# A second gather a round fetched row by row, by ScalarE, in two graph layers

## The chip, the cores and the metric

One core of one Trainium2 chip runs the whole program. The metric is the time of one execution in microseconds (us), the median of several; lower is better.

## The reference, cut to what matters

The input is x, 6250 nodes by 256 features, and 100000 edges (src, dst), sorted by dst. Each block normalizes x and adds its result back.

```python
h = jnp.maximum(_layernorm(x), 0.0)
# block 1: three SAGE layers, relu between them
deg = segment_sum(ones_like(src), dst); inv_deg = 1.0 / maximum(deg, 1.0)
def sage(h): 
    agg = segment_sum(h[src], dst, num_segments=6250)
    return h @ W_self + (agg * inv_deg[:, None]) @ W_neigh + b
x = x + sage2(relu(sage1(relu(sage0(h)))))
# block 2: a graph attention layer (gather, softmax by dst, sum), two batch norms, a feed-forward
```

The change touches the gather h[src] of the first two SAGE layers alone.

## The kernel before, in words

**Tiles and blocks.** The nodes are 49 tiles of 128. The edges are 196 blocks of 512; a block is four gathers of 128 rows of 256 words. In each SAGE layer the rows of a block land in one of seven slots of a ring in SBUF (slot = block mod 7). Since edges are sorted by dst, a tile of nodes needs about four blocks in a row, and a block is often shared by two tiles. TensorE multiplies one-hot matrices, which VectorE makes from dst (L946), with the rows of a block (L999) and so sums them by node; a slot is free when its block's last product is done.

**Engines in a SAGE layer.** GpSimd (POOL) issues the gathers as indirect DMAs, in order of the blocks (`gathers`, L789 to L807). ScalarE copies the tile's own rows for TensorE (`own_rows`, L1115), takes the transposed tile out of PSUM (`take_turned`, L1120), for which TensorE's products of the tile (L1020) wait, and applies the relu (L1136); after every eight tiles it stores the new rows to the table of the next layer (L1128, L1129). After tile 7 of layer 0 it also issues the loads of later weights (`late_setup_scalar`, L373 to L381), and VectorE builds tables for the attention (`batch_tables_vector`).

**SyncE's relay.** SyncE (SP) passes on both semaphores of the ring, in program order, one turn for each block (`relay`, L813 to L915): it frees the slot of a later block (`free`, L874) once TensorE has used what is in it, then waits until the turn's block has landed and announces it (`ready`, L878). A round is 28 turns, two halves of 14; seven rounds make a layer. In the first half round of layer 0 the slot freed is that of block n+7, after block n is announced; everywhere else it is that of block n+4, before block n is announced.

**One gather a round by hand.** In rounds 2 to 7 the fourth gather of the block at (half 0, n = 4) isn't issued by POOL. In the round before, SyncE has fetched its 128 rows one by one, with a DMA of 1 KB each, in 16 chunks of eight (`fetch_rows`, L830 to L836: eight indices are loaded into registers, then eight DMAs issued); at most turns from turn 7 on it issues one chunk. `place_rows` (L861) then copies the 128 rows to the ring with one DMA. The indices come from a list that SyncE prepares at the start (L816 to L828). POOL and SyncE count with `by_hand`, `hands_upto` and `landed_by_hand_slot`.

Of the kernel before, what the change touches and what calls it, by code (L numbers as in the profile page):

```python
# [39 lines left out]
LATE_T, EARLY_B = 4, 5  # L40
HAND_SLOT, HAND_J, HANDS_A_ROUND, HAND_ROWS = 4, 3, 1, 8


def gnn_kernel(nc, x, src, dst, sage_w, sage_b, Wq, bq, Wk, bk, Wv, bv, Wo, bo, W1, b1, W2, b2,
# [43 lines left out]
    dst16_dram = dram("dst16_dram", (1, EP), I16)  # L88
    hand_dram = dram("hand_dram", (NB, P), I32)

    with ExitStack() as ctx:  # L91
# [87 lines left out]
        o_hand = o_free + 5 * D + BJ * P + VS  # L179
        hand_rows = arena[:, o_hand:o_hand + HANDS_A_ROUND * D].rearrange("p (i d) -> p i d", d=D)  # L180
        assert o_hand + HANDS_A_ROUND * D <= o_se
        b_qkv = arena[:, o_proj:o_proj + 3 * D]
# [15 lines left out]
        HAND_CHUNKS = P // HAND_ROWS  # L198
        HAND_EVERY = 2 * BB // HANDS_A_ROUND
        HANDS = HANDS_A_ROUND * (NB // (2 * BB) - 1)  # L200
        o_list = o_hand + HANDS_A_ROUND * D
        hand_idx = arena[0:HAND_CHUNKS, o_list:o_list + HANDS * HAND_ROWS].bitcast(I32)
        assert o_list + HANDS * HAND_ROWS <= o_se
        s_node = sb("s_node", [P, NT, HEADS])
# [81 lines left out]
        walk_turned = sem("walk_turned")  # L286
        hand_in = [sem(f"hand_in{i}") for i in range(HANDS_A_ROUND)]
        hand_placed = sem("hand_placed")
# [29 lines left out]
        def apart(eng):  # L318

            eng.sem_inc(passed, 1)  # L320
# [441 lines left out]

        hand_regs = []
        IR = BB * BJ
# [8 lines left out]

        def by_hand(i2, half, n):

            return not (isinstance(i2, int) and i2 == 0) and half < HANDS_A_ROUND and n == HAND_SLOT

        def hands_upto(half, n):

            return min(half + (1 if n >= HAND_SLOT else 0), HANDS_A_ROUND)  # L780

        def landed_by_hand_slot(i2, half, n):
# [4 lines left out]
            return i2 * (16 * (2 * PER * BJ - HANDS_A_ROUND)) + (filled + 16 * (HANDS_A_ROUND - hands_upto(half, n)))  # L787
# [25 lines left out]
        def relay(sp, w):  # L813

            table_words = tables[w].rearrange("(o n) d -> o (n d)", o=1)
            if w == 0:  # L816
                for half in range(2):
                    load_indices(sp, half, half)
                sp.sem_inc(W["slots_free"], SLOTS)
                sp.wait_ge(walk_made, WALKED + 1)  # L820
                for h in range(2):
                    sp.dma_start(hand_dram[h * HB:(h + 1) * HB, :], raw_hand[:, h, :]).then_inc(edges_in, 16)
                sp.wait_ge(edges_in, 16 * (EDGE_DMAS + 2))
                first = 2 * BB + HAND_SLOT
                sp.dma_start(hand_idx.rearrange("c (g i) -> c g i", i=HAND_ROWS),
                             hand_dram[first:first + (HANDS - 1) * HAND_EVERY + 1:HAND_EVERY, :].rearrange("g (c i) -> c g i", i=HAND_ROWS)
                             ).then_inc(edges_in, 16)
                sp.wait_ge(edges_in, 16 * (EDGE_DMAS + 3))  # L828

            def fetch_rows(g, buffer, c):  # L830
                at = bass.ds(g * HAND_ROWS, HAND_ROWS)
                sp.load(hand_regs, hand_idx[c:c + 1, at])
                for r in range(HAND_ROWS):
                    row = sp.snap(hand_regs[r], min_val=0, max_val=(NP - 1) * D)
                    p = c * HAND_ROWS + r
                    sp.dma_start(hand_rows[p:p + 1, buffer, :], table_words[:, bass.ds(row, D)]).then_inc(hand_in[buffer], 16)  # L836

            def fetch(i2, half, n):

                first_round = isinstance(i2, int) and i2 == 0  # L840
                if isinstance(i2, int) and i2 == HALF - 1 and not (HANDS_A_ROUND == 2 and half == 0):
                    return
                if HANDS_A_ROUND == 2:
                    if first_round and half == 0:
                        return
                    turns, turn, g, buffer = list(range(BB)), n, (i2 * 2 - 1) + half, half
                else:
                    turns, turn, g, buffer = list(range(SLOTS, 2 * BB)), half * BB + n, i2, 0
                if turn not in turns:
                    return  # L850
                k = turns.index(turn)
                for c in range(k * HAND_CHUNKS // len(turns), (k + 1) * HAND_CHUNKS // len(turns)):
                    if c == 0 and first_round:
                        if w == 0:
                            sp.wait_ge(stored0, 16 * len(ln_groups))
                        else:
                            sp.wait_ge(W["stored"], since("stored", w, 0))
                            sp.wait_ge(last_stored[w - 1], LAST_STORES)
                    fetch_rows(g, buffer, c)

            def place_rows(i2, half, n):  # L861

                if HANDS_A_ROUND == 2:
                    if n != 0 or isinstance(i2, int) and i2 == 0:
                        return
                    before, buffer = (i2 - 1) + w * (HALF - 1), 1 - half
                else:
                    if half or n != 0 or isinstance(i2, int) and i2 == 0:
                        return
                    before, buffer = (i2 - 1) + w * (HALF - 1), 0  # L870
                sp.wait_ge(hand_in[buffer], (before + 1) * (16 * P))
                sp.dma_start(ring[:, HAND_SLOT * BJ + HAND_J, 0:D], hand_rows[:, buffer, :]).then_inc(hand_placed, 16)

# [4 lines left out]
            def ready(i, s, i2, half, n):  # L878
                if s == HAND_SLOT:
                    sp.wait_ge(landed[s], landed_by_hand_slot(i2, half, n) + w * (TOTAL["landed"] - 16 * HANDS))  # L880
                    if by_hand(i2, half, n):
                        apart(sp)
                        placed = w * HANDS + hands_upto(half, n) - HANDS_A_ROUND
                        sp.wait_ge(hand_placed, i2 * (16 * HANDS_A_ROUND) + 16 * placed)
                else:
# [223 lines left out]
        def sage_scalar(act, l):  # L1109
# [7 lines left out]
            def take_turned(t):  # L1117
                act.wait_ge(W["turned"], since("turned", l, t + 1))
                wait(act, W["out_done"], since("out_done", l, t))
                act.activation(lhs[:], tp, ACT.Copy).then_inc(W["lhs_made"], 1)  # L1120

            def store(t, n=1):
                act.wait_ge(W["h_made"], since("h_made", l, t + n))
# [44 lines left out]
            if l < 2:  # L1168
# [8 lines left out]
                with act.Fori(NT - 1 - GS, NT - 2) as t:  # L1177
                    step(t)
                store(NT - 1 - GS, GS - 1)
                step(NT - 2)  # L1180
                store(NT - 2)
                step(NT - 1)
                store(NT - 1)
# [983 lines left out]
        @block.scalar  # L2167
        def _(act):
            edges_scalar(act)
            norm_rows_scalar(act)  # L2170
# [56 lines left out]
```

## Time and profile before

| | us |
|---|---|
| median of 3 runs (lowest, highest) | 4295.82 (4293.27, 4297.07) |
| the profiled execution, its own time | 4291.09 |
| its span, first to last instruction | 4289.3 |
| POOL busy, all gathers | 3001.7 |
| TensorE busy | 3232.5 |
| ScalarE busy | 488.5 |

Busy time counts neither register work nor the issuing of DMAs on SyncE and ScalarE; these are seen in the views by line (SPq, ACTq). A timeline's row has the start, the time and the number of instructions it merges, and in brackets the engine's idle time before it and what ended that; several DMAs in one row are merged across the gaps between them.

### The profile page before, as it was taken

The page shows a single profiled execution, that of the slowest core. Times are in us where ns is not written, and L with a number is a line of the kernel's source. Part 1 is how long each engine was busy: PE and PEld are TensorE (multiplying, and loading weights), DVE is VectorE, ACT ScalarE, POOL GpSimd, SP SyncE. Part 2 cuts the span into 40 slices and gives each one's busy share as a digit, 9 for nine tenths or more (in the row PEclk, how much of TensorE's full clock was granted, in tenths as well). Part 3 has the DMA queues.
Part 4 walks back from the last instruction along what each step waited for, and adds up shares of the span by engine and source line. Part 5 has one row for each costly group of instructions (what it writes and reads, how often), then busy time and mean ns, then how long its engine had stood idle before and what let it go on. Part 6 is the DMA issues. An engine that isn't in the chain of part 4 may idle for free. (4 is left out here: it accounts for less than half of the span.)

```text
span 4289.3 us, 82655 instructions
## 1 busy us (share of the span) xinstructions
PE 3232.5 (75%) x13726; PEld 2343.7 (55%) x13729; DVE 2148.0 (50%) x6079; ACT 488.5 (11%) x1111; POOL 3001.7 (70%) x3136
## 2 busy tenths in 40 slices
PE   3777777777777677777787888787777777777798
PEld 2555555555555555555555665565655555555544
DVE  5343333333333333333454555555577777777733
ACT  4000000000000000000010101111111111111122
POOL 5677777777777777777777777776777777777200
PEclk9889888988898988888999999999788889897999
DMA  6354334334344344344444444445655555554311
GB/s 205 103 149 127 116 119 127 122 111 139 108 126 127 107 127 126 107 127 124 130 144 138 144 140 138 143 140 158 159 147 161 143 160 147 157 148 138 127 59 60
DMA packets 291381, 565.95 MB, mean 132 GB/s; under 512 B 107153, under 2 KB 183452, under 8 KB 286170
## 3 DMA queue, kind: packets, MB, share of 16 engines
q0 software_dynamic: 149472, 411.01, 33.1%
q10 hardware_dynamic: 70180, 89.46, 6.3%
q1 hardware_dynamic: 71510, 63.42, 4.8%
q14 instruction: 186, 1.52, 0.1%
q8 instruction: 33, 0.54, 0.0%
HBM read 486.11 MB, written 73.55 MB: 130 GB/s over the span
## 5 line engine op out<-in xcount | busy, mean ns | idle before, releaser
L801 POOL DMA_INDIRECT arena<-h_table,idx_v x2274 | 2158.7, 949 | 728.9 <-issue 666.6
L999 PE MATMUL banks<-arena 128*128 x5856 | 1539.7, 419 | 648.9 <-SPq L892 522.5
L999 PEld LDWEIGHTS banks<-arena 128*128 128x128 f32 x5856 | 1168.3, 207 | 986.3 <-issue 800.8
L946 DVE TENSOR_SCALAR arena<-iota_t,dst_e 128x128 f32<-128x128 f32 x2928 | 846.2, 310 | 807.3 <-PE banks L999 580.7
L1382 POOL DMA_INDIRECT arena<-vs_table,idx_v x764 | 762.7, 998 | 232.8 <-issue 226.7
L1600 PE MATMUL banks<-arena 128*128 x1952 | 519.5, 416 | 52.9 <-DVE arena L1944 52.7
L1600 PEld LDWEIGHTS banks<-arena 128*128 128x128 f32 x1952 | 366.7, 199 | 193.1 <-issue 121.4
L1052 DVE TENSOR_SCALAR small<-banks 128x1 f32<-128x1 f32 x147 | 23.2, 158 | 642.7 <-PE banks L1001 642.7
L1120 ACT ACTIVATE lhs<-banks 128x512 f32<-128x512 f32 x147 | 87.8, 597 | 2086.8 <-PE banks L1011 2086.6
L1020 PE MATMUL banks<-arena,lhs 128*128 128x256 f32 x1176 | 313.9, 413 | 5.8 <-ACT lhs L1120 0.2
L1944 DVE SCALAR_TENSOR_TENSOR arena<-iota_n,tile_base,dst_e 128x256 f32<-128x256 f32 x488 | 224.3, 482 | 117.6 <-PE banks L1600 116.9
L1020 PEld LDWEIGHTS banks<-arena,lhs 128*128 128x128 f32 x1176 | 224.2, 201 | 92.4 <-ACT lhs L1120 62.3
L1939 DVE TENSOR_TENSOR arena<-arena,banks (+1 forms) x196 | 238.9, 1219 | 31.7 <-issue 24.8
L934 DVE TENSOR_SCALAR iota_t<-iota_n,tile_base 128x128 f32<-128x128 f32 x147 | 46.0, 313 | 152.5 <-issue 152.5
L1011 PE MATMUL banks<-ident,tiles 128*128 128x128 f32 x294 | 67.1, 313 | 71.6 <-DVE tiles L1057 71.6
L1017 PE MATMUL banks<-arena,ones_row 1*128 1x256 f32 x294 | 109.6, 454 | 0.0
L1229 PE MATMUL banks<-arena 128*128 128x512 f32 x196 | 92.2, 593 | 2.2 <-DVE arena L1262 2.2
L1011 PEld LDWEIGHTS banks<-ident,tiles 128*128 128x128 f32 x294 | 35.0, 152 | 99.3 <-DVE tiles L1057 99.3
L2072 PE MATMUL banks<-arena 128*128 (+2 forms) x208 | 86.2, 568 | 1.1 <-DVE arena L2027 1.1
L2082 PE MATMUL banks<-arena 128*128 128x512 f32 (+1 forms) x208 | 86.4, 568 | 0.2 <-DVE arena L2036 0.2
L1115 ACT ACTIVATE tiles<-arena 128x256 f32 (+1 forms) x147 | 61.2, 416 | 201.1 <-issue 193.2
L1725 ACT ACTIVATE arena<-banks 128x272 f32<-128x272 f32 x62 | 24.5, 396 | 511.6 <-PE banks L1602 511.3
(264 smaller groups left out, 2447.9 us busy)
## 6 DMA issues: line engine op xcount, KB each, us to landing
arena<-h_table SPq DMA_DIRECT2D x2304, 1.0 KB
arena<-h_table,idx_v POOLq DMA_INDIRECT x2274
arena<-dst_dram SPq DMA_DIRECT2D x14, 1792.0 KB
arena<-vs_table,idx_v POOLq DMA_INDIRECT x764
h_table<-arena ACTq DMA_DIRECT2D x11, 1024.0 KB, 3.9
h_early<-arena ACTq DMA_DIRECT2D x10, 1024.0 KB
vs_table<-arena ACTq DMA_DIRECT2D x49, 132.0 KB
x_dram<-arena ACTq DMA_DIRECT2D x49, 128.0 KB
```

The source lines that it names most:

```text
L801: pool.indirect_dma_start(ring[0:edges_at, s * BJ + j, 0:width], None, table, bass.IndirectOffsetOnAxis(idx_v[0:edges_at, half, n * BJ + j ...
L946: dve.tensor_scalar(onehot[:, j, :], iota_t[:], dst_e[:, bass.ds(b * BJ + j, 1)], None, ALU.is_equal).then_inc(W["onehot_made"], 1)
L999: pe.matmul(agg[:, 0:D + 1], onehot[:, j, :], ring[:, (b % SLOTS) * BJ + j, 0:D + 1], start=False, stop=False).then_inc(W["onehot_used"], 1)
L1011: last = pe.transpose(tp[:, k, :], mean[:, k * P:(k + 1) * P], ident[:])
L1017: pe.matmul(dense[:, 0:D], ones_row[:], b_sage[0:1, l, :], start=True, stop=False)
L1020: last = pe.matmul(dense[:, 0:D], lhs[:, k, :], w_sage[:, l, k, :], start=False, stop=k == 2 * KD - 1)
L1120: act.activation(lhs[:], tp, ACT.Copy).then_inc(W["lhs_made"], 1)
L1229: pe.matmul(qk_ps, lhs_q[:, k, :], w_qkv[:, k, 0:2 * D], start=k == 0, stop=k == KD - 1)
L1382: pool.indirect_dma_start(v_ring[:, at, 0:VS], None, table, bass.IndirectOffsetOnAxis(idx_v[:, half, s * BJ + j:s * BJ + j + 1], 0)).then_ ...
L1600: pe.matmul(agg[:, 0:RW], onehot_v[:, j, :], v_ring[:, (b - (k - k % 2) * BB) * BJ + j, :], start=False, stop=False).then_inc(G["a_used"], 1)
L1939: dve.tensor_tensor(v, v, w.broadcast_to([P, BJ, HEADS, C]), ALU.mult).then_inc(G["rows_ready"], 1)
L1944: dve.scalar_tensor_tensor(onehot_v[:, j:j + 2, :], nodes_twice, tile_base[:, bass.ds(t, 1)], ends_of(b * BJ + j), ALU.add, ALU.is_equal). ...
```

## The change

In the first two SAGE layers (w < 2) a second gather a round, the fourth of the block at (half 1, n = 5), is no longer issued by POOL. ScalarE fetches its rows: in each of the first 40 tiles of a layer, between `own_rows` and `take_turned`, it loads 24 indices into registers and issues 24 DMAs of one row each, from the table in DRAM to a new buffer in DRAM (`tile_rows_dram`). Before it begins, it waits for the rows of the tile before to have landed. SyncE copies 128 rows of that buffer into the ring with one DMA, four turns ahead of the block. 40 tiles fetch 960 rows a layer, of which 768 are used. The list of indices needs two more small DMAs at the start. SyncE's own rows stay, but in the first round of layer 0 their 16 chunks begin at turn 14 and not at turn 7. In the last layer ScalarE fetches nothing.

```diff
+HAND_J, HAND_ROWS, TILE_ROWS = 3, 8, 24
+HAND_OF_SYNC, HAND_OF_SCALAR = (0, 4), (1, 5)
...
+        def hands_in(w):
+            return (HAND_OF_SYNC, HAND_OF_SCALAR) if w < 2 else (HAND_OF_SYNC,)
+        def by_hand(w, i2, half, n):
+            return not (isinstance(i2, int) and i2 == 0) and (half, n) in hands_in(w)
...
-                        for j in range(HAND_J if by_hand(i2, half, n) else BJ):
+                        for j in range(HAND_J if by_hand(w, i2, half, n) else BJ):
...
+                sp.dma_start(tile_idx[:, 0:HANDS * P].rearrange("a (g p) -> a g p", p=P),
+                             blocks_of(*HAND_OF_SCALAR).rearrange("(a g) p -> a g p", a=1)).then_inc(edges_in, 16)
+                rest = NT * TILE_ROWS - HANDS * P
+                sp.dma_start(tile_idx[:, HANDS * P:],
+                             hand_dram[0:4, :].rearrange("(a g) p -> a (g p)", a=1)[:, 0:rest]).then_inc(edges_in, 16)
+                sp.wait_ge(edges_in, 16 * (EDGE_DMAS + 5))
...
             def fetch(i2, half, n):
-                    turns, turn, g, buffer = list(range(SLOTS, 2 * BB)), half * BB + n, i2, 0
+                from_turn = BB if w == 0 and first_round else SLOTS
+                turn, turns = half * BB + n - from_turn, 2 * BB - from_turn
...
             def place_rows(i2, half, n):
+                if (half, n + AHEAD) == HAND_OF_SCALAR and w < 2:
+                    tile_rows_before = w * min(NT, 5 * GS)
+                    sp.wait_ge(tile_rows_in, i2 * (16 * TILES_A_HAND * TILE_ROWS) + tile_rows_before * (16 * TILE_ROWS))
+                    apart(sp)
+                    rows = tile_rows_dram[bass.ds(i2 * P - P, P), :]
+                    sp.dma_start(ring[:, HAND_OF_SCALAR[1] % SLOTS * BJ + HAND_J, 0:D], rows).then_inc(hand_placed, 16)
...
+            def fetch_rows(t):
+                if isinstance(t, int) and t == 0:
+                    table_stored(act, l)
+                    if l == 0:
+                        act.wait_ge(edges_in, 16 * (EDGE_DMAS + 5))
+                wait(act, tile_rows_in, (t + TILES_BEFORE) * (16 * TILE_ROWS))
+                apart(act)
+                act.load(tile_regs, tile_idx[:, bass.ds(t * TILE_ROWS, TILE_ROWS)])
+                for r in range(TILE_ROWS):
+                    row = act.snap(tile_regs[r], min_val=0, max_val=(NP - 1) * D)
+                    act.dma_start(tile_rows_dram[bass.ds(t * TILE_ROWS + r, 1), :], table_words[:, bass.ds(row, D)]).then_inc(tile_rows_in, 16)
...
-            def step(t):
+            def step(t, fetches=True):
                 own_rows(t)
+                if fetches:
+                    fetch_rows(t)
                 take_turned(t)
```

The last nine tiles of a layer call `step(t, False)`.

## Rows read from the trace of the kernel before

**Rows 1.** The page, busy time of each engine.

```profile
PE 3232.5 (75%) x13726; PEld 2343.7 (55%) x13729; DVE 2148.0 (50%) x6079; ACT 488.5 (11%) x1111; POOL 3001.7 (70%) x3136
```

**Rows 2.** Waits of POOL: who it waited for, us in total, times, longest.

```profile
POOL arena L801 <- issue: 676.1, 2218, 0.3
...
POOL arena L801 <- SPq L876: 62.6, 88, 27.5
```

**Rows 3.** Timeline of POOL in layer 0: start us, us, what, idle before.

```profile
68.62 0.94 POOL L801 DMA_INDIRECT arena<-h_table,idx_v  x1 [27.47 <-SPq L876]
...
83.64 0.96 POOL L801 DMA_INDIRECT arena<-h_table,idx_v  x1 [0.30 <-issue]
...
122.48 0.95 POOL L801 DMA_INDIRECT arena<-h_table,idx_v  x1 [0.30 <-issue]
132.32 0.94 POOL L801 DMA_INDIRECT arena<-h_table,idx_v  x1 [8.90 <-SPq L876]
...
232.74 0.96 POOL L801 DMA_INDIRECT arena<-h_table,idx_v  x1 [0.30 <-issue]
...
252.82 0.94 POOL L801 DMA_INDIRECT arena<-h_table,idx_v  x1 [0.30 <-issue]
```

**Rows 4.** Timeline of ScalarE at tiles 0 and 8 of layer 0.

```profile
76.01 0.40 ACT L1115 ACTIVATE tiles<-arena 128x256 f32<-128x256 f32 x1
77.72 0.60 ACT L1120 ACTIVATE lhs<-banks 128x512 f32<-128x512 f32 x1 [1.30 <-PE banks L1011]
...
80.78 0.41 ACT L1115 ACTIVATE tiles<-arena 128x256 f32 x1
...
213.33 2.52 ACTq L376 DMA_DIRECT2D h_early<-zeros  x2
...
236.36 0.42 ACT L1115 ACTIVATE tiles<-arena 128x256 f32 x1 [23.93 <-issue]
238.76 0.60 ACT L1120 ACTIVATE lhs<-banks 128x512 f32<-128x512 f32 x1 [1.98 <-PE banks L1011]
```

**Rows 5.** Timeline of TensorE in layer 0; eight L999 are one block.

```profile
64.08 3.56 PE L999 MATMUL banks<-arena 128*128 x8 [24.18 <-SPq L892]
...
80.31 1.90 PE L999 MATMUL banks<-arena 128*128 x8
...
105.38 3.39 PE L999 MATMUL banks<-arena 128*128 x8 [4.96 <-SPq L892]
...
225.29 11.91 PE L999 MATMUL banks<-arena 128*128 x40 [13.27 <-DVE arena L946]
...
241.35 7.22 PE L999 MATMUL banks<-arena 128*128 x32
```

**Rows 6.** SyncE's row transfers: by line (ns min/median/max), and one chunk in the timeline.

```profile
L832 SPq TENSOR_LOAD <-arena x288: 519/532/2167, 100.5 to 2832.6; - x144
...
L836 SPq DMA_DIRECT2D arena<-h_table x2304: 237/237/1197, 101.7 to 2836.3; - x192
...
395.14 3.22 SPq L836 DMA_DIRECT2D arena<-h_table  x8
```

**Rows 7.** By line: ScalarE's 128-row store of the last layer.

```profile
L1125 ACTq DMA_DIRECT2D x_dram<-arena x49: 347/350/1107, 2044.6 to 2984.7; - x49
L1125 ACTq FUSED_REGOPS  x44: 46/46/46, 2108.8 to 2966.5; - x44
L1125 ACTq MOVE x_dram<-arena x44: 29/29/29, 2108.9 to 2966.5; - x44
```

**Rows 8.** Waits of ScalarE in layer 1, 1060 to 1960 us.

```profile
ACT lhs L1120 <- PE banks L1011: 698.6, 45, 20.8
```

**Rows 9.** Waits of SyncE, 60 to 140 us.

```profile
SPq L889 <- ACT arena L650: 6.5, 1, 6.5
```

**Rows 10.** Timeline of all engines, 690.4 to 691.6 us.

```profile
690.54 1.07 SPq L836 DMA_DIRECT2D arena<-h_table  x3
690.62 0.35 ACTq L1128 DMA_DIRECT2D h_early<-arena  x1
```

More of the change, by code:

```diff
@@ L40 @@
 LATE_T, EARLY_B = 4, 5
-HAND_SLOT, HAND_J, HANDS_A_ROUND, HAND_ROWS = 4, 3, 1, 8
+HAND_J, HAND_ROWS, TILE_ROWS = 3, 8, 24
+HAND_OF_SYNC, HAND_OF_SCALAR = (0, 4), (1, 5)
 def gnn_kernel(nc, x, src, dst, sage_w, sage_b, Wq, bq, Wk, bk, Wv, bv, Wo, bo, W1, b1, W2, b2,
@@ L89, in gnn_kernel @@
     hand_dram = dram("hand_dram", (NB, P), I32)
+    tile_rows_dram = dram("tile_rows_dram", (NT * TILE_ROWS, D))
     with ExitStack() as ctx:
@@ L179, in gnn_kernel @@
         o_hand = o_free + 5 * D + BJ * P + VS
-        hand_rows = arena[:, o_hand:o_hand + HANDS_A_ROUND * D].rearrange("p (i d) -> p i d", d=D)
-        assert o_hand + HANDS_A_ROUND * D <= o_se
+        hand_rows = arena[:, o_hand:o_hand + D]
         b_qkv = arena[:, o_proj:o_proj + 3 * D]
@@ L198, in gnn_kernel @@
         HAND_CHUNKS = P // HAND_ROWS
-        HAND_EVERY = 2 * BB // HANDS_A_ROUND
-        HANDS = HANDS_A_ROUND * (NB // (2 * BB) - 1)
-        o_list = o_hand + HANDS_A_ROUND * D
+        HANDS = NB // (2 * BB) - 1
+        o_list = o_hand + D
         hand_idx = arena[0:HAND_CHUNKS, o_list:o_list + HANDS * HAND_ROWS].bitcast(I32)
-        assert o_list + HANDS * HAND_ROWS <= o_se
+        o_tile_list = o_list + HANDS * HAND_ROWS
+        tile_idx = arena[0:1, o_tile_list:o_tile_list + NT * TILE_ROWS].bitcast(I32)
+        assert o_tile_list + NT * TILE_ROWS <= o_se and HANDS * P <= NT * TILE_ROWS <= (HANDS + 4) * P and TILE_ROWS % 4 == 0 and HAND_ROWS % 4 == 0
         s_node = sb("s_node", [P, NT, HEADS])
@@ L286, in gnn_kernel @@
         walk_turned = sem("walk_turned")
-        hand_in = [sem(f"hand_in{i}") for i in range(HANDS_A_ROUND)]
+        hand_in = sem("hand_in")
+        tile_rows_in = sem("tile_rows_in")
         hand_placed = sem("hand_placed")
@@ L761, in since, with table_stored @@
             return v + w * TOTAL[name]
-        hand_regs = []
+        hand_regs, tile_regs = [], []
+        TILES_A_HAND = 6
+        assert TILES_A_HAND * TILE_ROWS >= P and TILES_A_HAND * HANDS <= 5 * GS
+        def table_stored(eng, w):
+            if w == 0:
+                eng.wait_ge(stored0, 16 * len(ln_groups))
+            else:
+                eng.wait_ge(W["stored"], since("stored", w, 0))
+                eng.wait_ge(last_stored[w - 1], LAST_STORES)
         IR = BB * BJ
@@ L772, in load_indices, with landed_by_hand_slot @@
             eng.dma_start(idx_v[:, half, :], src_e[:, bass.ds(i * IR, IR)]).then_inc(idx_in[half], 16)
[L774 to L782, printed above, removed]
+        def hands_in(w):
+            return (HAND_OF_SYNC, HAND_OF_SCALAR) if w < 2 else (HAND_OF_SYNC,)
+        def by_hand(w, i2, half, n):
+            return not (isinstance(i2, int) and i2 == 0) and (half, n) in hands_in(w)
+        HAND_SLOTS = {n % SLOTS: (half, n) for half, n in (HAND_OF_SYNC, HAND_OF_SCALAR)}
+        assert len(HAND_SLOTS) == 2 and min(HAND_SLOTS) >= LATE
+        def landed_by_hand_slot(w, i2, half, n):
             filled = 16 * BJ * (half * PER + n // SLOTS + 1)
@@ L786, in landed_by_hand_slot @@
                 return filled
-            return i2 * (16 * (2 * PER * BJ - HANDS_A_ROUND)) + (filled + 16 * (HANDS_A_ROUND - hands_upto(half, n)))
+            if HAND_SLOTS[n % SLOTS] not in hands_in(w):
+                return i2 * (32 * PER * BJ) + filled
+            still_due = 0 if (half, n) >= HAND_SLOTS[n % SLOTS] else 16
+            return i2 * (16 * (2 * PER * BJ - 1)) + (filled + still_due)
         def gathers(pool, w, width, may_fill):
@@ L823, in relay, with blocks_of, fetch_rows @@
                 sp.wait_ge(edges_in, 16 * (EDGE_DMAS + 2))
-                first = 2 * BB + HAND_SLOT
+                def blocks_of(half, n):
+                    first = 2 * BB + half * BB + n
+                    return hand_dram[first:NB:2 * BB, :]
                 sp.dma_start(hand_idx.rearrange("c (g i) -> c g i", i=HAND_ROWS),
[L826 to L832, printed above, removed]
+                             blocks_of(*HAND_OF_SYNC).rearrange("g (c i) -> c g i", i=HAND_ROWS)).then_inc(edges_in, 16)
+                sp.dma_start(tile_idx[:, 0:HANDS * P].rearrange("a (g p) -> a g p", p=P),
[4 more added lines that the diff above has]
+                sp.wait_ge(edges_in, 16 * (EDGE_DMAS + 5))
+            def fetch_rows(g, c):
+                sp.load(hand_regs, hand_idx[c:c + 1, bass.ds(g * HAND_ROWS, HAND_ROWS)])
                 for r in range(HAND_ROWS):
@@ L835, in fetch_rows @@
                     p = c * HAND_ROWS + r
-                    sp.dma_start(hand_rows[p:p + 1, buffer, :], table_words[:, bass.ds(row, D)]).then_inc(hand_in[buffer], 16)
+                    sp.dma_start(hand_rows[p:p + 1, :], table_words[:, bass.ds(row, D)]).then_inc(hand_in, 16)
             def fetch(i2, half, n):
                 first_round = isinstance(i2, int) and i2 == 0
-                if isinstance(i2, int) and i2 == HALF - 1 and not (HANDS_A_ROUND == 2 and half == 0):
+                if isinstance(i2, int) and i2 == HALF - 1:
@@ L842, in fetch @@
                     return
[L843 to L847, printed above, removed]
-                    turns, turn, g, buffer = list(range(SLOTS, 2 * BB)), half * BB + n, i2, 0
-                if turn not in turns:
+                from_turn = BB if w == 0 and first_round else SLOTS
+                turn, turns = half * BB + n - from_turn, 2 * BB - from_turn
@@ L850, in fetch @@
+                if turn < 0:
                     return
-                k = turns.index(turn)
-                for c in range(k * HAND_CHUNKS // len(turns), (k + 1) * HAND_CHUNKS // len(turns)):
+                for c in range(turn * HAND_CHUNKS // turns, (turn + 1) * HAND_CHUNKS // turns):
                     if c == 0 and first_round:
[L854 to L859, printed above, removed]
@@ L861, in place_rows @@
-            def place_rows(i2, half, n):
[L863 to L872, printed above, removed]
+                        table_stored(sp, w)
@@ new lines, in fetch @@
+                    fetch_rows(i2, c)
+            def place_rows(i2, half, n):
+                if isinstance(i2, int) and i2 == 0:
+                    return
+                if (half, n + AHEAD) == HAND_OF_SYNC:
+                    sp.wait_ge(hand_in, i2 * (16 * P) + w * HANDS * (16 * P))
+                    sp.dma_start(ring[:, HAND_OF_SYNC[1] % SLOTS * BJ + HAND_J, 0:D], hand_rows).then_inc(hand_placed, 16)
+                if (half, n + AHEAD) == HAND_OF_SCALAR and w < 2:
[4 more added lines that the diff above has]
+                    sp.dma_start(ring[:, HAND_OF_SCALAR[1] % SLOTS * BJ + HAND_J, 0:D], rows).then_inc(hand_placed, 16)
@@ L878, in ready @@
             def ready(i, s, i2, half, n):
-                if s == HAND_SLOT:
-                    sp.wait_ge(landed[s], landed_by_hand_slot(i2, half, n) + w * (TOTAL["landed"] - 16 * HANDS))
-                    if by_hand(i2, half, n):
+                if s in HAND_SLOTS:
+                    sp.wait_ge(landed[s], landed_by_hand_slot(w, i2, half, n) + w * (TOTAL["landed"] - 16 * HANDS))
+                    if by_hand(w, i2, half, n):
                         apart(sp)
-                        placed = w * HANDS + hands_upto(half, n) - HANDS_A_ROUND
-                        sp.wait_ge(hand_placed, i2 * (16 * HANDS_A_ROUND) + 16 * placed)
+                        sp.wait_ge(hand_placed, i2 * (16 * len(hands_in(w))) + (2 * w * HANDS - (1 if (half, n) == HAND_OF_SYNC and w < 2 else 0)) * 16)
                 else:
@@ L1120, in take_turned @@
                 act.activation(lhs[:], tp, ACT.Copy).then_inc(W["lhs_made"], 1)
+            table_words = tables[l].rearrange("(o n) d -> o (n d)", o=1)
+            TILES_BEFORE = l * 5 * GS
+            def fetch_rows(t):
[9 more added lines that the diff above has]
+                    act.dma_start(tile_rows_dram[bass.ds(t * TILE_ROWS + r, 1), :], table_words[:, bass.ds(row, D)]).then_inc(tile_rows_in, 16)
             def store(t, n=1):
@@ L1177, in sage_scalar @@
                 with act.Fori(NT - 1 - GS, NT - 2) as t:
-                    step(t)
+                    step(t, False)
                 store(NT - 1 - GS, GS - 1)
-                step(NT - 2)
+                step(NT - 2, False)
                 store(NT - 2)
-                step(NT - 1)
+                step(NT - 1, False)
                 store(NT - 1)
@@ L2168, in _ @@
         def _(act):
+            tile_regs.extend(act.alloc_register(f"tile_row{r}") for r in range(TILE_ROWS))
             edges_scalar(act)
```

## The prediction

> **What bounds the kernel now.** I read the page first. GpSimd (POOL) issues gathers through the three gather layers; its busy share of 70% looks unspectacular beside TensorE's 75% [rows 1], so the share alone doesn't settle it. The waits do: in 2218 cases POOL's idle time before a gather is "issue", 676.1 us in all, 0.30 us each, which is its own instruction cost; on a slot freed by SyncE it waits 62.6 us in 88 cases [rows 2], and 27.47 of those are the start of layer 0 and 8.90 one gap at 132.32 [rows 3]; most of the other 86 are the normal 0.30. From 232.74 to 252.82 there are 16 gathers [rows 3]: 1.255 us each, 0.95 busy and 0.30 issue. So POOL's cadence is the clock of the gather layers, and any other engine costs something only where its lateness eats the ring of seven slots and POOL stands. Such places are few: the start and tile 8 of layer 0. There I read the timelines of POOL, ScalarE and TensorE [rows 3 to 5], then the prices of issues [rows 6, 7].
>
> **Gathers removed.** In each of two layers, rounds 2 to 7 lose one gather: 12 x 1.25 = **15.0 us** off POOL's path. Nothing replaces them on POOL.
>
> **SyncE's first rows half a round later.** In the first round SyncE frees slot n+7 in lock-step: it may announce block n+1 only when TensorE has used block n. From turn 8 the present kernel puts a chunk of eight rows into every turn: 0.53 us for the register load and 3.22 us for the eight issues [rows 6], some 3.9 us with what lies between. TensorE then waits 4.96 us before the block at 105.38, and the next ones are the same; this is what ends in POOL's gap of 8.90 us [rows 3, 5]. Moved to turn 14, the chunks fall where freeing runs four blocks ahead. I take the gap as gone: 8.90 - 0.30 = **8.6 us** gained. But 16 chunks now go into 14 turns instead of 21. One chunk and one turn's own work take about the 5.0 us that POOL needs for a block, and two turns carry a second chunk, so SyncE enters the second round 2 x 3.9, about 8 us late. The ring takes some of it: at tile 8, where VectorE builds tables and TensorE stands 13.27 us, the slot that POOL needs at 232.74 is freed after the first of the five blocks begun at 225.29 [rows 3, 5], near 228.6; with 0.98 us from the end of a use to the next gather (67.64 to 68.62 at the start [rows 3, 5]) 3.2 us are spare. Loss: 8 - 3.2 = **4.8 us** (bounds 0, if all is caught up before tile 8, and 8).
>
> The three list transfers in place of one are issued where SyncE then waits 6.5 us for ScalarE's normalized rows [rows 9], so I cost them at nothing. Without that cover they would cost two more issues, some 1 us.
>
> **ScalarE's 24 rows a tile.** No row of this trace has a one-row transfer of ScalarE. The nearest: SyncE's row takes 0.237 us of issue, and eight of them 3.22 us, so 0.42 us from row to row with its register work [rows 6]. ScalarE's own 128-row store with two computed addresses takes 0.350 us, with 0.046 and 0.029 us of register work, which is 0.06 to 0.07 from start to start for each [rows 7]. Lower bound: ScalarE is quicker in proportion, 0.34 us a row. Upper: 0.350 plus SyncE's 0.18 between issues plus 0.13 for the second address, 0.66 us. I take 0.42 us at tile 0, whose destination is fixed, and 0.48 us in the loop; it is a row like SyncE's with part of one more address. With 1.1 us for loading 24 registers (eight take 0.53 [rows 6]) a fetch is 11.2 us at tile 0 and 12.6 us later (9.3 to 17 by the bounds).
>
> They are issued between ScalarE's copy of its own rows (L1115) and its take of the turned tile (L1120). What hides them: ScalarE waits 15.5 us per tile there, 698.6 us in 45 cases [rows 8]. A tile at POOL's pace is 772 x 1.25 / 49 = 19.7 us; ScalarE's round would be 12.6 plus 3.1 (77.72 to 80.78 [rows 4]) plus some 0.3, about 16 us. In steady state the fetch is therefore free. It isn't at two places.
>
> Tile 0 of layer 0: the seven blocks of the ring are there already, ScalarE waits only 1.30 us, and the take at 77.72 would come at 76.1 (just behind the start of L1115) + 11.2 = 87.3: 9.6 us later. Behind it stand TensorE's products of tile 0, then block 3, shared by tiles 0 and 1, whose slot POOL needs at 83.64; its use ends at 82.21 [rows 3 to 5], so 0.4 us are spare. After long idle TensorE's first eight matmuls took 3.56 us against 1.90 [rows 5]; I add 1.5. Loss: 9.6 + 1.5 - 0.4 = **10.7 us**. At 0.34 us a row it is 8.8.
>
> Tile 8: late_setup_scalar keeps ScalarE from 213.33 to 236.36; the take at 238.76 would come at 236.5 + 12.6 = 249.1, 10.3 us later [rows 4], and 1.5 more for slow first products. The block used from 241.35 to 243.2 frees the slot that POOL needs at 252.82 [rows 3, 5], 8.7 us spare, of which 3.2 are used up by SyncE's lateness above. Loss: 11.8 - 5.5 = **6.3 us** (3 at 0.34 us a row).
>
> Layer 1 has neither place: at its tile 0 ScalarE has long waits and the stores that the fetch waits for have been issued by itself before. The placing transfer waits in SyncE for tile rows three tiles old, so for nothing; it is one more issue of SyncE a round.
>
> **Sum.** Gained 15.0 + 8.6 = 23.6; lost 10.7 + 4.8 + 6.3 = 21.8: 1.8 us faster. The profiled execution took 4291.09 us, so 4289.3 by it; it lies 4.7 under the median of the runs shown, 4295.82, so I forecast **4294 us**.
>
> **A rule against it.** SyncE's three rows from 690.54 ran at 0.237 us and their usual step while ScalarE issued a store from 690.62, which took its usual 0.35 us [rows 6, 7, 10]; the two don't hold each other up. The Trainium skill, Perfetto Trace Analysis, section "DMA Instruction — HWDGE (DVE, Sync)", says that the descriptor generator is shared by two sequencers and locked for one at a time. By that rule rows of ScalarE would queue behind SyncE's; the trace doesn't agree for 128-row stores, and no run here shows rows beside rows. As a mechanism of this kernel it is the third rival below.
>
> **Rivals.**
> - ScalarE's issue is short (0.2 us a row: 5 to 6 us a fetch). Then tile 0 loses 82.0 - 77.7 + 1.5 - 0.4 = 5.4 and tile 8 nothing; with 4.8 for SyncE that is 23.6 - 10.2 = 13.4 faster, 4282 us. For it: ScalarE's 128-row issue is 0.350 us. Against: SyncE's single row still costs 0.42. Chance 0.17.
> - Other side: ScalarE becomes the bound. From 0.63 us a row its round of 24 rows, 1.1 and 3.4 us passes 19.7 (nearer 0.58 where a store or a cold matmul is added); at 0.66 it is 20.3, 0.6 us over, on 80 tiles 50 us: about 4345 us. For it: two computed addresses a row. Against: 0.66 needs every upper bound at once. Chance 0.10.
> - ScalarE's rows wait for SyncE's. SyncE issues for 1.9 of each 5 us while fetching, so some 10 of 24 rows would wait 0.1 to 0.24 us: a fetch of 15 us, 2.3 more at tile 8 and no reserve: 4298 to 4303 us. Chance 0.06.
> - The half round's backlog costs the whole 8 us, or the gap at 132 stays: 4297 to 4303 us. Chance 0.07.
> - The 12 gathers give nothing, since landings set the pace: the 15.0 is lost, 4309 us. Against it the 0.30 us waits. Chance 0.05.
>
> **How the numbers follow.** The forecast case has 0.55 and its own range 4288 to 4301. A measurement of this kernel can tell about 0.2%, 8.6 us, from no change. Faster by more: the first rival and a tail of the forecast, 0.22. Slower by more: the second and the fifth rival and 0.05 of the upper ends of the third and fourth, 0.20. Within: the rest, 0.58. The range 4283 to 4306 leaves out about half of the first rival and the second with part of the fifth.
>
> **What would show it.** Right: POOL L801 has 12 gathers fewer; no gap at 132, but one of some 10 us near 84 to 94 ended by SyncE, and gaps of a few us between 200 and 270; ScalarE's row in the loop 0.42 to 0.55 us apart; layer 1 shorter by 7.5 us; L1120 waits for TensorE 2 to 4 us a tile. Wrong: no gap near 84 (fetch hidden), POOL waits on SyncE all through layers 0 and 1 (ScalarE bound), or a layer 1 that isn't shorter.

## The result, and the profile after

The changed kernel takes 4780.06 us, median of 4 runs (4778.73 to 4784.49), beside 4294.55 for the kernel before on the same chip: a ratio of 1.113, 95% interval [1.111, 1.115]. It is 11% slower, and the forecast of 4294 us was wrong. The profiled spans differ by 488.7 us (4778.0 against 4289.3).

First the waits. POOL's and ScalarE's of the kernel after, engine and line, who it waited for, us in total, times, longest; L820 is the gather (L801 before), L893 the freeing of a slot by SyncE (L876), L1136 the take of the turned tile (L1120):

```profile
POOL arena L820 <- issue: 672.2, 2146, 5.1
POOL arena L820 <- SPq L893: 569.7, 148, 29.8
...
ACT lhs L1136 <- DMA tile_rows_dram<-h_table: 1583.0, 78, 23.8
ACT lhs L1136 <- PE banks L1027: 860.5, 67, 35.9
...
PE banks L1036 <- ACT lhs L1136: 758.7, 79, 18.5
```

POOL waited 62.6 us on freed slots before [rows 2]; now it is 569.7, 507 more; less the 15 us of the gathers removed, that is the whole loss, within some 4 us. Read from the bottom, the rows name the chain: TensorE's products (L1036) wait for ScalarE's take, the take waits behind the 24 transfers that ScalarE issues before it, and 78 of the 80 fetching tiles have that wait. One round of ScalarE in the middle of layer 0 (start, us, what, idle before):

```profile
422.46 0.42 ACT L1131 ACTIVATE tiles<-arena 128x256 f32 x1
424.44 18.16 ACTq L1152 DMA_DIRECT2D tile_rows_dram<-h_table  x24
442.77 0.60 ACT L1136 ACTIVATE lhs<-banks 128x512 f32<-128x512 f32 x1 [19.90 <-DMA tile_rows_dram<-h_table]
447.33 0.39 ACT L1170 ACTIVATE arena<-banks 128x256 f32 x1 [3.96 <-PE banks L1036]
447.75 0.42 ACT L1131 ACTIVATE tiles<-arena 128x256 f32 x1
```

From one copy of the own rows to the next it is 25.29 us, and nothing in it is slack: 1.98 to the first row, 18.3 for the rows, 4.98 from the take to the next copy. A tile of the kernel before took 19.7 at POOL's pace, so ScalarE's round is now the pace. POOL shows it from the other side, with one or two stands a tile:

```profile
424.62 0.97 POOL L820 DMA_INDIRECT arena<-h_table,idx_v  x1 [4.58 <-SPq L893]
...
438.31 0.94 POOL L820 DMA_INDIRECT arena<-h_table,idx_v  x1 [3.86 <-SPq L893]
...
450.82 0.97 POOL L820 DMA_INDIRECT arena<-h_table,idx_v  x1 [4.07 <-SPq L893]
```

The price of a row, in the instructions of its lines (ns min/median/max, first and last start):

```profile
L1152 ACTq MOVE tile_rows_dram<-h_table x3792: 29/29/41, 72.0 to 2323.7; - x200
L1152 ACTq DMA_DIRECT2D tile_rows_dram<-h_table x1920: 519/527/1022, 72.1 to 2323.8; - x192
...
L1151 ACTq FUSED_REGOPS  x1920: 35/63/85, 72.0 to 2323.6; - x192
...
L1149 ACTq TENSOR_LOAD <-arena x80: 1484/1495/5214, 70.2 to 2304.3; - x80
```

The issue alone takes 0.527 us, where SyncE's row takes 0.237 [rows 6] and ScalarE's 128-row store 0.350 [rows 7]. From row to row it is (18.16 - 0.527) / 23 = **0.767 us**; I had taken 0.48, with 0.66 as the upper bound.

The sum of the loss: 80 rounds, 25.3 - 19.7 = 5.6 us each, are 448 us. Seven further rounds have a group store in them and take 5 us more (from 493.37 to 523.82 it is 30.45), 36 in all; tile 0 comes 10.6 later (88.29 against 77.72 [rows 4]). Of the rest, tile 8 of layer 0 loses more than an ordinary round (its take comes 49.6 us after the one before, where it was 29.5), and the last nine tiles of a layer, which fetch nothing, give some back. The last takes of layers 0 and 1 show how it divides, 255.2 us in layer 0 (1024.36 before) and 233.4 in layer 1 (1999.17 before, 488.6 in all):

```profile
1279.57 0.60 ACT L1136 ACTIVATE lhs<-banks 128x512 f32<-128x512 f32 x1 [10.96 <-PE banks L1027]
...
2487.80 0.60 ACT L1136 ACTIVATE lhs<-banks 128x512 f32<-128x512 f32 x1 [10.06 <-PE banks L1027]
```

All of it lies in the two layers that fetch.

**What I asked next.** The trace says that ScalarE's round is the bound, but not why a row is so dear. The packets on ScalarE's queue offered a reason. The queue's row of the page (packets, MB, share) went up from 70180 packets:

```profile
q10 hardware_dynamic: 131620, 91.54, 6.3%
```

61440 more is 32 a row. By their sizes in the trace, 30720 of them are of 64 B and as many of 4 B: each row goes from DRAM to DRAM as sixteen pieces of 64 B, each with a packet of 4 B of its own. A row that is one piece shows two packets (74020 on this queue in e7, 3840 more for 1920 rows). So there were two questions: is the round the bound, or do the small packets slow the DMA engines and with them the gathers; and is it the pieces that make an issue long.

### The profile page after: what moved, and what is told of

It reads as the page before. It is cut to its first block and busy times, and to the rows that moved or that the text cites. A ratio compares the mean times of both kernels' runs of the same rounds, so it can differ in the third digit from the quotient of the medians.

```text
span 4778.0 us, 90708 instructions
## 1 busy us (share of the span) xinstructions
PE 3246.0 (68%) x13728; PEld 2383.1 (50%) x13729; DVE 2135.1 (45%) x6079; ACT 488.6 (10%) x1112; POOL 2988.0 (63%) x3124
## 5 line engine op out<-in xcount | busy, mean ns | idle before, releaser
L820 POOL DMA_INDIRECT arena<-h_table,idx_v x2262 | 2143.9, 948 | 1232.1 <-issue 662.7
L1015 PE MATMUL banks<-arena 128*128 x5856 | 1445.0, 403 | 341.9 <-SPq L908 222.1
L962 DVE TENSOR_SCALAR arena<-iota_t,dst_e 128x128 f32<-128x128 f32 x2928 | 834.7, 304 | 1494.4 <-PE banks L1015 1256.2
L1015 PEld LDWEIGHTS banks<-arena 128*128 128x128 f32 x5856 | 1138.5, 202 | 638.2 <-issue 460.1
L1036 PE MATMUL banks<-arena,lhs 128*128 128x256 f32 x1176 | 431.4, 530 | 766.9 <-ACT lhs L1136 758.7
L1036 PEld LDWEIGHTS banks<-arena,lhs 128*128 128x128 f32 x1176 | 296.6, 265 | 877.1 <-ACT lhs L1136 813.7
L1634 PE MATMUL banks<-arena 128*128 x1952 | 518.1, 415 | 52.5 <-DVE arena L1978 52.5
L1634 PEld LDWEIGHTS banks<-arena 128*128 128x128 f32 x1952 | 365.6, 198 | 192.0 <-issue 120.8
L1136 ACT ACTIVATE lhs<-banks 128x512 f32<-128x512 f32 x147 | 87.8, 597 | 2456.4 <-DMA tile_rows_dram<-h_table 1583.0
L1073 DVE TENSOR_SCALAR tiles<-banks,small 128x256 f32<-128x256 f32 x147 | 71.1, 484 | 18.4 <-PE banks L1027 6.7
```

The source lines that it names most:

```text
L962: dve.tensor_scalar(onehot[:, j, :], iota_t[:], dst_e[:, bass.ds(b * BJ + j, 1)], None, ALU.is_equal).then_inc(W["onehot_made"], 1)
L1015: pe.matmul(agg[:, 0:D + 1], onehot[:, j, :], ring[:, (b % SLOTS) * BJ + j, 0:D + 1], start=False, stop=False).then_inc(W["onehot_used"], 1)
L1036: last = pe.matmul(dense[:, 0:D], lhs[:, k, :], w_sage[:, l, k, :], start=False, stop=k == 2 * KD - 1)
L1634: pe.matmul(agg[:, 0:RW], onehot_v[:, j, :], v_ring[:, (b - (k - k % 2) * BB) * BJ + j, :], start=False, stop=False).then_inc(G["a_used"], 1)
```

## The experiments

Ratios are to the kernel before, timed beside each run, with 95% intervals. In the edits `...` stands for lines left out, `bass.ds` is written `ds`, and `then_inc` is left out where it is unchanged.

**Two pieces for sixteen (e1).**

```diff
-tile_rows_dram = dram("tile_rows_dram", (NT * TILE_ROWS, D))
+tile_rows_dram = dram("tile_rows_dram", (2, NT * TILE_ROWS, D // 2))
...
-act.dma_start(tile_rows_dram[ds(t * TILE_ROWS + r, 1), :], table_words[:, ds(row, D)])
+act.dma_start(tile_rows_dram[:, ds(t * TILE_ROWS + r, 1), :],
+              table_words[:, ds(row, D)].rearrange("o (a d) -> a o d", a=2))
```

> The changed kernel with each one-row transfer written as two pieces of 512 B instead of sixteen of 64 B; same rows, same queue, same places. Theory A (ScalarE's round is the bound, and the sixteen pieces are what makes the issue long): the issue falls from 0.527 us towards SyncE's 0.237 us, say 0.24 to 0.32, a row from 0.766 to about 0.5 us, the fetch of a tile from 20.1 to 12 to 14 us, and ScalarE's round to 17 to 19 us, under TensorE's 19.7: 4280 to 4300 us. Theory B (a row on ScalarE costs 0.77 us in any form, because of its register work and its destination in DRAM): 4760 to 4790 us. Theory C (the number of small packets loads the DMA engines and so the gathers): packets of the fetch fall to an eighth, so the loss falls to about an eighth, 4340 to 4370 us, with the fetch still near 20 us.

Measured: 4960.46 us, 1.156 [1.154, 1.157], slower still than the changed kernel. ScalarE's issues, by line:

```profile
L1152 ACTq DMA_DIRECT2D tile_rows_dram<-h_table x1920: 583/599/1234, 72.3 to 2503.3; - x192
```

None of the three theories gave this time. The second half of theory A fell: an eighth of the pieces made the issue longer, 0.599 us. Theory C falls too: the queue is back to 77860 packets and the kernel is slower. The waits of SyncE between 330 and 1000 us say the same, before and in the changed kernel, which has this one wait alone:

```profile
SPq L892 <- DMA arena<-h_table,idx_v: 221.6, 59, 4.4
...
SPq L893 <- PE banks L1015: 281.4, 41, 20.1
```

Before, SyncE waited for gathers to land; after, never in this stretch, only for TensorE. What stays is the round. In e1's timeline, 18 of a tile's 24 transfers:

```profile
454.56 15.33 ACTq L1152 DMA_DIRECT2D tile_rows_dram<-h_table  x18
```

From row to row it is (15.33 - 0.599) / 17 = 0.867 us, 0.10 more than in the changed kernel (0.072 of it in the issue); 24 of them are 2.4 us a tile, on 80 tiles 192, which covers the 180 us between the two. B, a price of ScalarE in any form, was still alive.

**The same rows to SBUF (e2).**

```diff
+stage = arena[64:64 + TILE_ROWS, o_tile_list:o_tile_list + D]
...
-act.dma_start(tile_rows_dram[ds(t * TILE_ROWS + r, 1), :], table_words[:, ds(row, D)]).then_inc(tile_rows_in, 16)
+act.dma_start(stage[r:r + 1, :], table_words[:, ds(row, D)]).then_inc(tile_rows_in, 16)
...
+# ahead of the next tile's rows:
+act.dma_start(tile_rows_dram[ds(t * TILE_ROWS - TILE_ROWS, TILE_ROWS), :], stage).then_inc(tile_rows_out, 16)
```

The load of the registers also moves ahead of a wait.

> The changed kernel with the 24 rows of a tile fetched to SBUF, one piece of 1 KB each as SyncE's rows are, and one more transfer a tile from there to the place in DRAM. Theory A (ScalarE's round; issue by pieces): issue 0.24 us, row 0.45 to 0.5 us, fetch 11 to 12.5 us, 4275 to 4300 us. Theory B (a row costs 0.77 us on ScalarE in any form): 4760 to 4800 us. Theory C (small packets): about the time before, 4290 us, but with an issue still of 0.5 us.

Measured: 4286.22 us, 0.9985 [0.9976, 0.9994]. ScalarE's and SyncE's rows by line, and the store of 24 rows:

```profile
L1155 ACTq DMA_DIRECT2D arena<-h_table x1920: 243/247/677, 72.5 to 1819.0; - x192
...
L863 SPq DMA_DIRECT2D arena<-h_table x2304: 237/238/1157, 123.8 to 2831.8; - x192
...
L1163 ACTq DMA_DIRECT2D tile_rows_dram<-arena x80: 342/348/825, 87.8 to 1828.8; - x80
```

A stretch of its timeline in which both engines issue rows:

```profile
701.82 20.27 SPq L863 DMA_DIRECT2D arena<-h_table  x26
...
712.40 9.82 ACTq L1155 DMA_DIRECT2D arena<-h_table  x24
```

B falls: a ScalarE row to SBUF has an issue of 0.247 us, 0.42 from row to row, and the 486 us are gone. The two engines' rows don't hold each other up: 790 of ScalarE's 1920 issues overlap one of SyncE's in time, and their median is 247 ns like that of the others; SyncE's keep 238.

**Half the rows (e3).**

```diff
-HAND_J, HAND_ROWS, TILE_ROWS = 3, 8, 24
+HAND_J, HAND_ROWS, TILE_ROWS = 3, 8, 12
```

and 64 rows instead of 128 in the list and in the placing transfer; the kernel leaves out the upper 64 rows of each of these gathers.

> The changed kernel with 12 rows a tile instead of 24, each still of sixteen pieces; the upper 64 rows of each fourth gather that ScalarE takes over are left out (older contents of the slot stay). Theory A (ScalarE's round against TensorE's 19.7 us a tile): fetch 12 x 0.77 = 9.2 to 10.5 us, round 14.5 to 16 us, under 19.7, so almost the whole loss goes: 4275 to 4300 us. Theory C (the load of small packets on the DMA engines): half the packets, half the loss: about 4535 us.

Measured: 4278.94 us, 0.9967 [0.9956, 0.9978]. The issue stays at 0.528 us; the take now waits for TensorE again:

```profile
422.62 9.00 ACTq L1153 DMA_DIRECT2D tile_rows_dram<-h_table  x12
432.99 0.60 ACT L1137 ACTIVATE lhs<-banks 128x512 f32<-128x512 f32 x1 [11.23 <-PE banks L1028]
```

Half of the dear rows don't bring half of the loss. Beside e5 below, which fetches no rows, they cost 12.8 us, and POOL's only stands of over 1 us in these layers, the start apart, make that up: 3.86 us at 87.86, 2.10 at 230.55 and 7.01 at 257.28, at tile 0 and around tile 8. From 280 to 2000 us POOL never waits more than 0.3 us. So there is a threshold, ScalarE's round against the tile, and no load in proportion to packets.

**No rows, and the shift alone (e5, e4).** e5 takes `fetch_rows` and the placing out of the changed kernel, so it leaves out the rows of these twelve gathers; e4 changes one line of the kernel before:

```diff
-turns, turn, g, buffer = list(range(SLOTS, 2 * BB)), half * BB + n, i2, 0
+turns, turn, g, buffer = list(range(BB if w == 0 and first_round else SLOTS, 2 * BB)), half * BB + n, i2, 0
```

> The changed kernel without ScalarE's rows and their placement; the 12 gathers of GpSimd stay removed, so those quarters of 12 blocks are left out (older contents of the slot stay); SyncE's first rows stay half a round later. It gives what the removed gathers and SyncE's shift are worth without their price. By my sum (15.0 + 8.6 - 4.8): 18.8 us less, about 4276 us. Rival: the removed gathers give nothing because GpSimd waits for slots instead: about 4291 us or more.

> The kernel before with one edit: SyncE's first rows begin at turn 14 instead of 7 in layer 0. My sum: the 8.9 us gap of GpSimd at tile 2 goes, about half of it is given back to the backlog, 4 us less: 4289 us. Rival: the backlog takes it all, 4293 us. With the run without ScalarE's rows, which was 26.9 us under the kernel before where I had 18.8, it says whether the shift or the 12 gathers were sized too low.

Measured: e5 4266.13 us, 0.9942 [0.9928, 0.9955], which is 25 us, between 19 and 31, where I expected 18.8; e4 4285.34 us, 0.9984 [0.9975, 0.9993], 7 us, between 3 and 11, where I expected 4. In e4 the gap of 8.90 us [rows 3] is gone, and the block that it stood before goes on at POOL's pace:

```profile
132.55 0.94 POOL L801 DMA_INDIRECT arena<-h_table,idx_v  x1 [0.30 <-issue]
```

The difference of the two is 18 us for 12 gathers, where 15.0 was taken; by these intervals that can't be told apart. Neither gain was where the prediction failed.

**Sixteen pieces to SBUF (e6), one piece from DRAM to DRAM (e7).** These two cross the pieces with the destination. e7 fetches 251 of a row's 256 words and leaves out the last five columns of the twelve gathers.

```diff
 # e6
+act.dma_start(stage[:, r, :], table_words[:, ds(row, D)].rearrange("o (a d) -> (o a) d", a=16))
 # e7
+act.dma_start(tile_rows_dram[ds(t * TILE_ROWS + r, 1), 0:251], table_words[:, ds(row, 251)])
```

> The run with rows fetched to SBUF, but each row now lands on 16 partitions, so that it is sixteen pieces of 64 B again. Theory D (the long issue belongs to a transfer from DRAM to DRAM, whatever its pieces): issue 0.25 to 0.35 us, 4280 to 4310 us. Theory P (it belongs to a transfer of more than one piece): issue 0.5 to 0.6 us, fetch near 20 us, 4760 to 4960 us.

> The changed kernel with 251 of a row's 256 words fetched by ScalarE, which leaves each transfer one piece from DRAM to DRAM; the last five columns of the twelve quarters are left out. Theory D (DRAM to DRAM): issue 0.5 to 0.6 us, 4760 to 4960 us. Theory P (pieces): issue near 0.25 us, fetch 12 us, 4280 to 4300 us.

Measured: e6 4345.09 us, 1.012 [1.011, 1.014]; e7 4943.74 us, 1.152 [1.151, 1.154]. The issues of e6, then of e7:

```profile
L1155 ACTq DMA_DIRECT2D arena<-h_table x1920: 334/334/1110, 73.0 to 1889.5; - x192
```

```profile
L1152 ACTq DMA_DIRECT2D tile_rows_dram<-h_table x1920: 579/592/1226, 72.4 to 2486.8; - x192
```

Theory D holds. One piece from DRAM to DRAM takes 0.592 us, sixteen to SBUF 0.334. Pieces cost something, 0.087 us for fifteen more to SBUF, but the destination costs more, and from DRAM to DRAM the sixteen were even the cheapest form. e6's time missed the range of D, 4280 to 4310, and shows that the threshold is near. Its round:

```profile
715.11 0.60 ACT L1138 ACTIVATE lhs<-banks 128x512 f32<-128x512 f32 x1 [14.14 <-DMA arena<-h_table]
719.56 0.38 ACT L1181 ACTIVATE arena<-banks 128x256 f32 x1 [3.85 <-PE banks L1038]
720.08 0.42 ACT L1133 ACTIVATE tiles<-arena 128x256 f32 x1
720.46 0.37 ACTq L1163 DMA_DIRECT2D tile_rows_dram<-arena  x1
723.15 11.66 ACTq L1155 DMA_DIRECT2D arena<-h_table  x24
734.99 0.60 ACT L1138 ACTIVATE lhs<-banks 128x512 f32<-128x512 f32 x1 [14.49 <-DMA arena<-h_table]
```

That is 19.88 us with 11.7 for its rows, 0.49 us each: just past 19.7. On 80 tiles this 0.2 us is only 14 of the 59 us that e6 lies over e2. The rest by an estimate: a round with a group store takes 25.7 us (the next take comes at 760.68), 6 more than the pace, in seven rounds 42; and up to 280 us POOL's stands over 1 us take 9 us more than in e2. Together this is 65.

**The same on SyncE (e10).**

```diff
 # the kernel before
-hand_rows = arena[:, o_hand:o_hand + HANDS_A_ROUND * D].rearrange("p (i d) -> p i d", d=D)
+hand_rows = dram("hand_rows", (P, HANDS_A_ROUND, D))
```

> The kernel before, without ScalarE's rows, with SyncE's rows landing in DRAM instead of SBUF; its placing transfer reads them from there. It asks whether the long issue is ScalarE's own or belongs to a one-row transfer from DRAM to DRAM on either engine. If to the transfer: issue 0.50 to 0.55 us instead of 0.237, a chunk of eight rows 5.5 to 6 us instead of 3.22, more than the 5.0 us that GpSimd needs for a block, and the kernel clearly slower, 4330 to 4600 us. If ScalarE's own: issue 0.24 to 0.33 us, 4290 to 4310 us.

Measured: 4465.76 us, 1.040 [1.039, 1.042]. SyncE's issues by line, then POOL's wait on freed slots:

```profile
L836 SPq DMA_DIRECT2D hand_rows<-h_table x2304: 492/492/1535, 103.2 to 3020.4; - x192
```

```profile
POOL arena L801 <- SPq L876: 254.8, 169, 27.7
```

One edit of the destination doubles SyncE's issue, 0.492 against 0.237 [rows 6], just under the 0.50 to 0.55 expected, and POOL's wait on freed slots goes from 62.6 us [rows 2] to 254.8, 192 more, while the kernel loses 173. The price belongs to the transfer, not to ScalarE.

**A version that beats both (e8, e9).** e2 stood 20.1 us over e5. Where, POOL's stands in e2 show; the last row is its wait on slots from 280 to 2000 us (total, times, longest):

```profile
90.03 0.94 POOL L822 DMA_INDIRECT arena<-h_table,idx_v  x1 [6.80 <-SPq L895]
...
203.14 0.95 POOL L822 DMA_INDIRECT arena<-h_table,idx_v  x1 [3.23 <-SPq L895]
...
264.73 0.97 POOL L822 DMA_INDIRECT arena<-h_table,idx_v  x1 [11.69 <-SPq L895]
```

```profile
POOL arena L822 <- SPq L895: 14.3, 47, 0.3
```

Less 0.30 each, the three are 20.8 us: tile 0, a place before tile 8, and tile 8. After that the rows cost nothing. e5 has none of the three. e8 leaves the first tile of each group of eight without rows and issues the store of the 24 rows at the end of a tile; e9 starts SyncE's first rows at turn 10 too.

```diff
-step(t)                                        # t in the group g
+step(g * GS)                                   # no rows
+step(g * GS + k + 1, g * (GS - 1) + k)         # k = 0 to 6, rows of place g * 7 + k
...
-from_turn = BB if w == 0 and first_round else SLOTS
+from_turn = 10 if w == 0 and first_round else SLOTS      # e9 alone
```

> The run with rows fetched to SBUF, but with no rows at the first tile of each group of eight (tiles 0, 8, 16, ...; 35 of 40 tiles carry the rows, and 32 are needed), and with the transfer to DRAM issued at the end of a tile instead of ahead of the next one's rows. That run stood 20.1 us over the one without rows, and by its trace it had lost 10 us against it by tile 7 and 15 more at tile 8, after which it only regained. If these places are the price: 4266 + 3 to 8, so 4269 to 4274 us. Rival: the price is spread over all tiles, and moves to tiles 1 and 9 with the rows: 4283 to 4288 us.

> The run of rows on seven tiles of eight, with SyncE's first rows from turn 10 instead of 14 in layer 0: the same sixteen chunks over 18 turns instead of 14. In that run GpSimd was 15.5 us ahead of the kernel before at tile 2 and only 0.3 us behind it at tile 7, so the denser chunks had taken it all back. If their density is the price: 3 to 8 us less, 4262 to 4267 us. Rival: the gap of 8.9 us at tile 2 comes back in part with the earlier start: 4268 to 4273 us.

Measured: e8 4269.68 us, 0.9949 [0.9936, 0.9963]; e9 4269.44 us, 0.9944 [0.9931, 0.9958]. Tile 8 of e2 and of e8 in ScalarE's timeline:

```profile
243.04 0.42 ACT L1133 ACTIVATE tiles<-arena 128x256 f32 x1 [24.75 <-issue]
...
257.63 0.60 ACT L1138 ACTIVATE lhs<-banks 128x512 f32<-128x512 f32 x1 [14.17 <-DMA arena<-h_table]
```

```profile
238.58 0.42 ACT L1133 ACTIVATE tiles<-arena 128x256 f32 x1 [25.23 <-issue]
240.21 0.60 ACT L1138 ACTIVATE lhs<-banks 128x512 f32<-128x512 f32 x1 [1.21 <-PE banks L1029]
```

The take of tile 8 comes 1.6 us after the copy instead of 14.6, and e8 lies 3.6 us over e5, as expected. e8 makes two edits at once, and its time doesn't part them; but of e2's stands those at tile 0 and tile 8 are gone in its trace, and one of 3.68 us at 197.88 is left. e9 lacks that one too, and POOL begins layer 1 at 1003.98 instead of 1007.00; yet its time doesn't differ from e8's. The 3 to 8 us that I expected of e9 didn't come, nor did the gap of its rival: after the start POOL stands no longer than 1.19 us in these layers.

## Why the prediction was wrong

**The step that failed is the price of ScalarE's row**, "a row like SyncE's with part of one more address", 0.48 us. Measured: 0.767. The nearest row that I took, SyncE's [rows 6], lands in SBUF; ScalarE's lands in DRAM and starts there. I priced the second computed address and not the destination. The address is a small part: at tile 0, where the destination is fixed, the issue took 0.52 us too, and from row to row it was (12.65 - 0.52) / 18 = 0.674 us, so the address adds 0.09 where I had added 0.06. These rows of the kernel after show it:

```profile
74.92 0.52 ACTq L1152 DMA_DIRECT2D tile_rows_dram<-h_table  x1
75.41 0.40 ACT L1131 ACTIVATE tiles<-arena 128x256 f32<-128x256 f32 x1
75.59 12.65 ACTq L1152 DMA_DIRECT2D tile_rows_dram<-h_table  x19
88.29 0.60 ACT L1136 ACTIVATE lhs<-banks 128x512 f32<-128x512 f32 x1 [12.49 <-issue]
```

The upper bound, 0.66, was built from transfers with one end in SBUF as well [rows 6, 7], and so failed with them. No row of before had a transfer from DRAM to DRAM of one row, and the bound should have said so.

**"In steady state the fetch is therefore free" failed with it.** My round was 16 us of 19.7; it is 25.3. The terms: the rows 24 x 0.767 = 18.4 instead of 11.5; from the copy to the first row 1.98 instead of 1.4; from the take to the next copy 4.98 instead of 3.1. The last one I hadn't thought of. After ScalarE's lateness TensorE has been idle for 9.96 us before its products, and these are slower. TensorE's products of one tile in the timeline after, then all of them by line (ns min/median/max):

```profile
443.42 3.78 PE L1036 MATMUL banks<-arena,lhs 128*128 128x256 f32 x8 [9.96 <-ACT lhs L1136]
```

```profile
L1036 PE MATMUL banks<-arena,lhs x1176: 379/631/796, 88.9 to 3470.7; 128*128 128x256 f32 x196
```

Before, the median was 379 ns. The granted clock was 0.77 over 420 to 445 us, between its levels of 1.2 and 2.4 GHz, against 0.88 in 400 to 800 us before. So once ScalarE was the bound, the bound itself got 1.9 us longer, some 150 us over 80 tiles. Over the whole execution the granted clock was 0.845 after, and 0.891 to 0.895 in e2, e3 and e8, where TensorE's products wait far less for the take (59.7 us in all in e2, against 758.7). That the idle time lowered the clock is read from this alone; no run changed the one without the other.

**The second rival had the mechanism and a tenth of its size.** "ScalarE becomes the bound", chance 0.10, 4345 us at 0.66 us a row. By its own formula 0.767 gives 24 x 0.767 + 1.1 + 3.4 = 22.9, 3.2 over, 256 us; the longer load of the registers, the slower products and the group stores make up the rest to 486. Its point of change, 0.63 or 0.58 us a row, was too high: with the measured 1.98 and 4.98 it is (19.7 - 6.96) / 24 = 0.53 (0.61 with the products at their old pace), and with e6's extra transfer a row of 0.49 was past it. Of the signs that I had named for being wrong two came: POOL waits on SyncE all through both layers, and layer 1 is longer, not shorter.

**What held, and what held by luck.** The twelve gathers held (18 us by e4 and e5, 15.0 taken), and the shift within its noise (7, between 3 and 11, by e4; 3.8 net taken). But the 4.8 that I took off the shift isn't there: between 150 and 2000 us POOL waits on SyncE no longer than 0.3 us in e4 and e5; if anything of it shows, it is the 2.9 us near 200 us in e2, together with ScalarE's rows. The two dear places were the right ones, and that the fetch is free in steady state is true of rows at 0.42 us: this is e2. Their sum came out by luck: I had 10.7 + 6.3 = 17.0 for tile 0 and tile 8, and POOL's stands in e2 are 6.5 + 11.4 = 17.9. The forecast was thus near that of another kernel, e2, 4286. At tile 0 I had the take at 87.3 and it came at 88.29, but by two errors against each other: the rows took 0.674 us each, not 0.42, and began at 72.12, ahead of the copy at 75.41, since ScalarE's issuing runs ahead of its arithmetic. One reading was loose without harm: SyncE's 16 chunks in 21 turns of the first round are not one in every turn.

**The rival of a shared generator** is settled by e2: rows beside rows keep their 0.247 and 0.238 us. The rule that I had weighed, of the Trainium skill, Perfetto Trace Analysis, section "DMA Instruction — HWDGE (DVE, Sync)", is not what bound this kernel.

**A rule that speaks to the failed step.** ScalarE spent 18.3 of 25.3 us a tile on issuing. The Trainium skill, DMA: Bandwidth & Descriptors, section "Issuing engines are not separate DMA queues", says that a second issuing engine saves only the time to initiate a transfer, and that this is usually small beside the transfer. For these one-row transfers the trace doesn't agree with the second half: from the start of a tile's last issue to the end of its last packet it is 1.7 us (median of the 80 tiles), 0.53 of them the issue, and the 24 issues stand one behind the other.

## What to carry to other kernels

Before pricing a DMA's issue by a neighbour's, compare where both ends lie: the same kilobyte cost an issuing engine 0.24 to 0.25 us to SBUF in one piece and 0.49 to 0.60 us from DRAM to DRAM. An engine with long waits is free only up to its round: add up all of the round, with the work of others that stands between its own steps, and compare it with the pace; 12 rows of 0.77 us cost 13 us, all of it in the first nine tiles, and 24 cost 11%. Where work must be slipped in beside a bound, leave out the places where its cover is gone; here tile 0 and tile 8 of layer 0 carried 17.9 of the some 20 us that the rows still cost.

## What the runs showed of the hardware that was not expected

- The issue of a one-row transfer of about 1 KB, ns, median: to SBUF one piece 247 (ScalarE) and 238 (SyncE), sixteen pieces 334; from DRAM to DRAM sixteen pieces 527 (ScalarE) and 492 (SyncE), two pieces 599, one piece 592. From SBUF to DRAM 24 rows took 348. So DRAM as destination doesn't make it long, and fifteen pieces more to SBUF add 87 ns; both ends in DRAM double it. Why, and why fewer pieces take longer there, no run here tells.
- 61440 more small packets cost the gathers nothing that can be seen: POOL's own time for a gather was 0.95 us as before, SyncE no longer waited for a landing between 330 and 1000 us, and with half as many (e3) POOL stood nowhere after 280 us.
- ScalarE's issue of transfers runs ahead of its own arithmetic: rows went out from 72.12 us while normalizing still ran to 75.5.
